# Attention and FP4 feed-forward in one kernel: earlier loads, pairwise deviations and a new order on four engines

## The diff under test

The row of biases is loaded on ScalarE's queue, ahead of its other two loads, instead of on SyncE's. The bias products stand ahead of the first turn of x. The denominators' opening product is split into one for each pair, placed in the two query banks, and issued at the start. The residual's epsilon becomes a column of PSUM that the variance sums along, so that GpSimd's addition falls away, and the deviations are computed by pairs. The Silu table is loaded just before the first silu. Twelve unread 16-bit products of 512 columns are added on TensorE: four and one in the start, two and five around the first turn of x1's scales. The lists of all four engines have a new order.

```diff
@@ SyncE
-            sp.wait_ge(bias_rows_zeroed, 1)
-            sp.dma_start(bias_rows[0:1, :], bias_row_in).then_inc(bias_row_loaded, 16)
@@ PSUM banks
-        den_columns = bank[7][:, 2 * P:2 * P + TILES * HEADS]
-        res_bank = (bank[0], bank[1], bank[2], bank[3])
+        den_columns = tuple(b[:, 2 * P:2 * P + PAIR * HEADS] for b in query_bank)
+        res_bank = (bank[0], bank[1], bank[3], bank[2])
@@ VectorE, functions
+            def invert_denominators(j):
+                dve.wait_ge(den_product, j + 1)
+                nc.vector.reciprocal(flat(pair(z, j)), den_columns[j]).then_inc(z_done, 1)
+            def place_eps(t):
...
+                nc.vector.memset(res_bank[t][:, P:P + 1], ATTN_EPS_COLUMN).then_inc(eps_placed, 1)
@@ VectorE, order
             weight_amax(UP)
+            rope_keys(0)
             weight_amax(DOWN)
+            rope_keys(1)
+            key_heads()
+            place_eps(0)
+            place_eps(1)
             weight_scales()
-            rope_keys(0)
-            key_heads()
-            rope_keys(1)
-            invert_denominators()
+            place_eps(2)
+            invert_denominators(0)
             widen_z(0)
+            mask_heads()
+            invert_denominators(1)
             widen_z(1)
-            mask_heads()
...
             times_gamma(1)
+            add_attention(0)
+            add_attention(1)
             weight_values(GATE)
-            add_attention(0)
+            x1_amax(0)
             times_gamma(2)
-            add_attention(1)
             times_gamma(3)
+            add_attention(2)
+            add_attention(3)
+            x1_ratio(0)
             weight_values(UP)
-            add_attention(2)
-            x1_amax(0)
-            x1_ratio(0)
-            add_attention(3)
+            x1_amax(1)
+            x1_values(0)
             weight_values(DOWN)
-            x1_values(0)
-            x1_amax(1)
             x1_ratio(1)
@@ GpSimd
-            def res_rstds(t):
-                here = slice(t, t + 1)
-                pool.wait_ge(res_var_done, t + 1)
-                nc.gpsimd.tensor_scalar(res_spread[:, here], res_var[:, here], 1.0, EPS_ATTN_LN, ALU.mult, ALU.add
...
+            def res_rstds(j):
+                pool.wait_ge(res_var_done, PAIR * (j + 1))
+                nc.gpsimd.tensor_tensor(pair(res_rstd, j), pair(res_var, j), pair(power, j), ALU.pow).then_inc(res_rstd_done, 1)
+            def x1_rstds(j):
+                pool.wait_ge(x1_var_done, PAIR * (j + 1))
+                nc.gpsimd.tensor_tensor(pair(x1_rstd, j), pair(x1_var, j), pair(power, j), ALU.pow).then_inc(x1_rstd_done, 1)
@@ ScalarE
+            def start_loads():
+                act.wait_ge(bias_rows_zeroed, 1)
+                act.dma_start(bias_rows[0:1, :], bias_row_in).then_inc(bias_row_loaded, 16)
+                act.dma_start(w_kv[:, :], w_kv_in).then_inc(w_kv_loaded, 16)
+                act.dma_start(pack[:, :], pack_in).then_inc(pack_loaded, 16)
+
+            load_gelu()
+            start_loads()
...
             keep_kv()
             weight_square(GATE)
-            widen_weight(DOWN)
-            nc.scalar.activation(table_probe[:, 1:2], power[:, 0:1], ACT.Silu)
             weight_square(UP)
             weight_scale_t(GATE)
             res_variance(0)
             res_variance(1)
-            weight_scale_t(UP)
...
-            x1_scale_t(0)
-            x1_square(0)
-            x1_variance(0)
             centre_x1(2)
             centre_x1(3)
+            x1_variance(0)
+            x1_square(0)
+            x1_scale_t(0)
             x1_variance(1)
+            load_silu()
+            silu_of(0)
+            x1_square(1)
             x1_scale_t(1)
-            x1_square(1)
             x1_variance(2)
+            silu_of(1)
             x1_variance(3)
@@ TensorE
+            def keep_warm_after_gate_values(n):
+                pe.wait_ge(w_t_done, GATE + 1)
+                keep_warm(n, grid_lane[w_lane[GATE]])
+            def open_denominators(j):
+                pe.wait_ge(vector_consts, 1)
+                nc.tensor.matmul(den_columns[j], ones[:, :], eps_z[:, :], start=True, stop=False, skip_group_check=True)
...
             keep_warm(WARM_UP)
+            open_denominators(0)
+            open_denominators(1)
+            keep_warm(4)
+            bias_keys_values(1)
+            bias_keys_values(0)
             turn_xn(0)
-            bias_keys_values(0)
-            bias_keys_values(1)
+            keep_warm(1)
             turn_xn(1)
+            project_queries(0)
             project_keys_values(0)
             project_keys_values(1)
-            project_queries(0)
-            open_denominators()
             project_queries(1)
-            turn_tables()
             sum_keys()
             keys_times_values(0)
-            denominators()
+            denominators(0)
             keys_times_values(1)
+            denominators(1)
+            centre_kv()
+            turn_z(0)
+            turn_tables()
             open_residual(0)
...
             weight_scale_turn(DOWN)
+            keep_warm_after_gate_values(2)
+            x1_scale_turn(0)
+            keep_warm_after_gate_values(5)
+            x1_grid(0)
             weight_grid(DOWN)
-            x1_scale_turn(0)
-            x1_grid(0)
             gate(0)
             up(0)
+            gate(1)
             x1_scale_turn(1)
-            gate(1)
+            x1_grid(1)
             up(1)
-            x1_grid(1)
```

More of the change, by code:

```diff
@@ L49 @@
 H_FLOOR = FP4_MAX * LEAST_SCALE
+ATTN_EPS_COLUMN = (EPS_ATTN_LN * CHANNELS) ** 0.5
 X_GUARDED = X_BLOCKS * GUARDED
@@ L105, in build @@
         power = sb("power", [P, TILES])
-        eps_z = sb("eps_z", [P, TILES * HEADS])
+        eps_z = sb("eps_z", [P, PAIR * HEADS])
         shift_tile = sb("shift_tile", [P, P])
@@ L136, in build @@
         res_var = sb("res_var", [P, TILES])
-        res_spread = sb("res_spread", [P, TILES])
         res_rstd = sb("res_rstd", [P, TILES])
@@ L188, in build @@
         gate_bank = (bank[0], bank[1])
-        up_bank = (bank[2], bank[3])
-        down_bank = (bank[0], bank[1], bank[2], bank[3])
-        warm_bank = bank[7]
+        up_bank = (bank[3], bank[2])
+        down_bank = (bank[0], bank[1], bank[3], bank[2])
+        warm_bank = bank[5]
         x_loaded = [sem(f"x_loaded{j}") for j in range(PAIRS)]
@@ L241, in build @@
         q_odd_done = sem("q_odd_done")
+        eps_placed = sem("eps_placed")
         res_product = sem("res_product")
         res_var_done = sem("res_var_done")
-        res_spread_done = sem("res_spread_done")
         res_rstd_done = sem("res_rstd_done")
@@ L380, in widen_z @@
                 last.then_inc(wide_z_done, 1)
+            def place_eps(t):
+                if t < PAIRS:
+                    dve.wait_ge(k_done, t + 1)
+                    dve.wait_ge(v_done, t + 1)
+                elif t == PAIRS:
+                    dve.wait_ge(k_heads_done, 1)
+                else:
+                    dve.wait_ge(q_z_done, 1)
+                nc.vector.memset(res_bank[t][:, P:P + 1], ATTN_EPS_COLUMN).then_inc(eps_placed, 1)
             def queries_over_den(j):
@@ L407, in add_attention @@
                 dve.wait_ge(res_gamma_done, t + 1)
-                dve.wait_ge(res_rstd_done, t + 1)
+                dve.wait_ge(res_rstd_done, t // PAIR + 1)
                 dve.wait_ge(x_beta_done, 1)
@@ L446, in hidden @@
                 dve.wait_ge(up_product, t + 1)
-                dve.wait_ge(x1_rstd_done, t + 1)
+                dve.wait_ge(x1_rstd_done, t // PAIR + 1)
                 nc.vector.scalar_tensor_tensor(out=h[:, t, :, 0:FP4_BLOCK],
@@ L478, in outputs, with zero_bias_rows, set_constants @@
                 nc.vector.tensor_tensor(y[:, t, :], down_bank[t][:, 0:P], x1[:, t, :], ALU.add).then_inc(y_done, 1)
[L480 to L484, removed]
+            def zero_bias_rows():
+                nc.vector.memset(bias_rows[:, :], 0.0).then_inc(bias_rows_zeroed, 1)
+            def set_constants():
+                nc.vector.memset(ones[:, :], 1.0)
+                nc.vector.memset(eps_z[:, :], EPS_Z / P)
+                nc.vector.memset(shift_tile[:, :], QK_SHIFT)
+                nc.vector.memset(floor_row[:, :], FLOOR_PART).then_inc(vector_consts, 1)
+            zero_bias_rows()
+            set_constants()
             in_stats(0)
@@ L503, in _ @@
             queries_over_den(1)
+            place_eps(3)
             even_queries(1)
@@ L524, in _ @@
             hidden_inverse(0)
+            x1_values(1)
             hidden_ratio(0)
-            x1_values(1)
             hidden(1)
@@ L530, in _ @@
             hidden_ratio(1)
-            hidden_values(0)
             hidden(2)
@@ L534, in _ @@
             hidden_inverse(2)
+            hidden_values(0)
             hidden_ratio(2)
-            hidden_values(1)
             hidden(3)
@@ L539, in _ @@
             hidden_inverse(3)
+            hidden_values(1)
             hidden_ratio(3)
```

(152 more changed lines are left out.)

18 lines of the change are left out of this document (3 added, 15 removed).

## The computation

```python
x = L0_attn_x                                   # (8, 512, 128) f32
h = layernorm(x)
q = gelu(h @ Wq.T + bq) + 0.21                  # 16 heads of 8
k = gelu(h @ Wk.T + bk) + 0.21
v = h @ Wv.T + bv
z = 1 / (q . mean_n(k) + 1e-6)                  # per head and token
kv = (rope(k) / sqrt(n)).T @ (v / sqrt(n))      # per head, 8 x 8
a = rope(q) @ kv * z + h
x = x + layernorm(a) * gamma + beta
u = layernorm(x)
g = fp4(u) @ fp4(w_gate).T                      # 352 hidden
y = fp4(u) @ fp4(w_up).T
out = x + fp4(silu(g) * y) @ fp4(w_down).T
# fp4: blocks of 16, scale = max|.|/6, rounded to the grid 0, .5, 1, 1.5, 2, 3, 4, 6
```

## The kernel as it stood

| What | Value |
|---|---|
| Median time (2 runs) | 55.04 us (54.91 to 55.17) |
| Profiled execution: its time / span of its slowest core | 54.57 us / 52.4 us |
| Spans of the 8 cores | 49.8 to 52.4 us |
| Granted TensorE clock, core by core | 0.900 to 0.967 |
| PE busy | 40.8 us (78%) |
| DVE (VectorE) busy | 29.6 us (57%) |
| ACT (ScalarE) busy | 21.0 us (40%) |
| POOL (GpSimd) busy | 16.4 us (31%) |
| Chain that ended last | PE 52%, ACT 14%, DMA 8%, POOL 7%, DVE 5% |

### One profiled run, no edit

The page is one execution under the profiler, slowest core; times in us unless marked ns, Lnnn a source line. Parts: engine busy times, 40 slices in busy tenths (PEclk is TensorE's granted clock), DMA queues, the critical chain, the costliest instruction groups (busy, mean ns, idle before and its releaser), DMA issues.

```text
span 52.4 us, 826 instructions; the slowest of 8 cores (49.8 to 52.4 us)
## 1 busy us (share of the span) xinstructions
PE 40.8 (78%) x248; PEld 28.7 (55%) x248; DVE 29.6 (57%) x88; ACT 21.0 (40%) x62; POOL 16.4 (31%) x44
## 2 busy tenths in 40 slices
PE   3990599999999998999543469999389889765920
PEld 1310253388899985999321446565137377745910
DVE  3457714941906299704799364004999998960620
ACT  3920110052792003999950930087064644133000
POOL 3205850049993000003985262007303030300000
PEclk9999999999999999999999655557999999999999
DMA  0492995000000000000000000000000000011011
GB/s 0 121 254 51 271 223 174 20 0 0 0 0 0 0 0 0 0 13 0 6 0 0 0 0 0 0 0 6 0 0 0 0 0 13 0 50 50 0 50 50
DMA packets 2262, 1.77 MB, mean 34 GB/s; under 512 B 209, under 2 KB 2258, under 8 KB 2258
## 3 DMA queue, kind: packets, MB, share of 16 engines
q1 hardware_dynamic: 1970, 1.51, 10.6%
q10 hardware_dynamic: 288, 0.21, 2.0%
HBM read 1.46 MB, written 0.26 MB: 33 GB/s over the span
## 4 chain that ended last, share of the span: by engine, by line
PE 52%; ACT 14%; DMA 8%; POOL 7%; issue 5%; DVE 5%; SPq 3%; ACTq 1%; DVEq 0%
DMA bias_rows<-in_bias_row 8%; PE bank L805 7%; PE bank L813 5%; POOL res_rstd L560 5%; PE bank L958 5%; PE bank L948 5%; PE bank L986 4%; PE bank L907 4%; PE bank L894 3%; ACT L745 2%; PE bank L839 2%; ACT h_scale_t L724 2%; PE bank L823 2%; PE bank L901 2%; PE bank L840 2%
## 5 line engine op out<-in xcount | busy, mean ns | idle before, releaser
L894 PE MATMUL bank<-floor_row,const-bfloat16-1.0 128*128 128x384 bf16 (+1 forms) x9 | 3.0, 332 | 3.0 <-ACT h_square L720 1.6
L948 PE MATMUL bank<-w_t,xq_t 128*128 128x352 f32 x8 | 4.5, 660 | 0.7 <-DVE xq_t L441 0.7
L448 DVE SCALAR_TENSOR_TENSOR h<-bank,x_rstd,silu 128x352 f32<-128x352 f32 x4 | 2.3, 581 | 4.1 <-ACT silu L715 3.9
L724 ACT ACTIVATE h_scale_t<-bank 128x384 f32<-128x384 f32 x4 | 2.0, 491 | 6.6 <-PE bank L907 6.6
L958 PE MATMUL bank<-w_t,xq_t 128*128 128x352 f32 x8 | 4.2, 622 | 0.0
L590 POOL COPY h_wide<-h_amax 128x352 f32<-128x352 f32 x4 | 1.9, 481 | 7.1 <-DVE h_amax L456 7.1
L805 PE MATMUL bank<-bias_rows,ones 128*128 128x512 f32 x4 | 3.8, 1094 | 0.3 <-DMA bias_rows<-in_bias_row 0.3
L565 POOL TENSOR_TENSOR x_rstd<-x_var,power 128x1 f32<-128x1 f32 x4 | 2.2, 550 | 5.4 <-ACT unread L700 5.4
L639 ACT COPY xn_t<-bank 128x256 f32<-128x256 f32 x2 | 0.7, 372 | 7.6 <-PE bank L799 7.6
L784 PE MATMUL bank<-const-bfloat16-1.0 128*128 128x512 bf16 x7 | 3.1, 624 | 0.8 <-PEq L1100 0.8
L894 PEld LDWEIGHTS bank<-floor_row,const-bfloat16-1.0 128*128 128x128 bf16 x9 | 0.9, 103 | 5.2 <-ACT h_square L720 3.1
(11 more groups left out here) (131 smaller groups left out, 115.9 us busy)
## 6 DMA issues: line engine op xcount, KB each, us to landing
w_ffn<-in_w_ffn SPq DMA_DIRECT2D x3, 192.0 KB, 5.7
x_in<-in_x SPq DMA_DIRECT2D x2, 128.0 KB, 2.7
rope<-in_rope SPq DMA_DIRECT2D x1, 256.0 KB, 5.7
out<-y SPq DMA_DIRECT2D x4, 64.0 KB, 1.5
w_kv<-in_w_kv ACTq DMA_DIRECT2D x1, 128.0 KB, 3.1
rows<-in_rows SPq DMA_DIRECT2D x1, 128.0 KB, 4.8
pack<-in_pack ACTq DMA_DIRECT2D x1, 80.5 KB, 4.3
bias_rows<-in_bias_row SPq DMA_DIRECT2D x1, 1.0 KB
```

The costliest lines, as they stand in the source:

```text
L448: nc.vector.scalar_tensor_tensor(out=h[:, t, :, 0:FP4_BLOCK], in0=up_bank[t % 2][:, 0:HIDDEN].rearrange("p (b k) -> p b k", k=FP4_BLOCK), ...
L724: nc.scalar.mul(h_scale_t[:, t], scale_lane[h_lane[t]][:, 0:HIDDEN_PAD], 1.0 / FP4_MAX).then_inc(h_scale_t_done, 1)
L894: nc.tensor.matmul(to[:, 0:n], nc.const_aps.tensor(1.0, [P, P], BF16), floor_row[:, 0:n], start=True, stop=False, skip_group_check=True)
L948: nc.tensor.matmul(gate_bank[t % 2][:, 0:HIDDEN], xq_t[:, t, :], w_t[:, GATE, 0:HIDDEN], start=True, stop=True).then_inc(gate_product, 1)
```

## A guess before measuring

The prediction took three stretches of the execution's chain to carry the time: 1.0 + 2.0 + 1.5 - 0.5 = 4.0, and 0.7 for the silu, so 55.04 - 4.7 = 50.3 us, between 48.6 and 52.2.

## Measured

The changed kernel takes 43.62 us (median of 11 runs) and the kernel before 54.86 us (median of 10 runs on the same chip).

What follows compares the result with a forecast made beforehand.

Steps and rivals of the forecast that it cites:

- the early silu: At the first silu on ScalarE: it no longer waits for all four variances, worth 0.7 us.
- the hidden stage: After 38 us: VectorE and TensorE fill this stretch as before, so nothing was counted.
- The start: Up to attention's end: the earlier bias row lets the bias products run ahead of x's turn; about 1.0 us.
- the middle: Before x1's scales: no Silu table load ahead of the variances, two deviation operations instead of eight; 2.0 us counted.
- Clock: From 28.3 to 34.9 us: seven unread products hold TensorE's clock in most cores; gate and up products and grids gain 1.5 us.
- Table load: Before the first silu on ScalarE: the Silu table's load returns there and costs perhaps 0.5 us.
- The forecast's worst case: Bias row no earlier, delaying all by 0.8; TensorE's clock falls; Silu table load wholly in the path with 1.5: 56.4 us.

## Afterwards

### Why the prediction was right in direction and 6.7 us off in size

The main cause of the 11.2 us is the new order of ScalarE, VectorE and TensorE from the first gate product on, which keeps TensorE from waiting and from losing its clock. With the old order put back there, and all else as changed, the kernel took 50.63 us instead of 43.62, 7.0 us more, at a clock of 0.927 to 0.965. Most of that is one place in ScalarE's list. With only the first two silus and their table load moved back behind the second pair's square, scales and variances, it took 48.66 us, 5.0 us more. These runs and the changed kernel's were not all on one chip; by their ratios to the kernel before the differences are 7.1 and 5.0 us.

The steps of the forecast that failed are therefore the early silu, priced at 0.7 us, and the hidden stage, put at nothing. The start and the middle were named rightly and sized too low.

**Start: 1.0 us forecast up to the end of attention, 1.94 us measured on the slowest core, 1.3 us in the median core.** The direction and the release by the bias row were right. The forecast took the bias products' 3.75 us as fixed; they took 2.00 us on the chain. It also started them at 5.2, where they started at 6.37, because the four unread products ahead of them took 1.71 us and the denominators' openings 0.69. Without the start's five unread products the bias products started at 4.48, and the time was 43.24 us: the earlier row and the order make this gain, and no run divides the two.

**Middle: 2.0 us forecast for the scales of x1, about 2.9 us measured.** TensorE turned x1's first scales at 23.45 instead of 28.30; of these 4.85 us the start had given 1.94. The mechanism was named (the Silu table's 1.28 us and six of eight small GpSimd operations leave the chain); its size was put too low, at 2.2 us less 0.2 for VectorE's order, and 2.2 is not the sum of its parts. The parts that it named come to 3.4: 1.28 for the table, and 3.52 us of GpSimd (24.33 to 27.85) less the two operations that are left (0.71 and 0.69). No run divides the measured 2.9 us between table, deviations and order.

**Clock: 1.5 us forecast, held by seven unread products.** The size was fair, but the products are not what holds the clock in the changed kernel. With the seven left out it took 43.62 us, the same as with them, at a clock of 1.000 in all cores. In the kernel before, the clock fell near 29.3 us, ahead of the gate products, behind 3 us in which TensorE was busy for 1.17 us, as it waited for x1's scales. In the changed kernel the scales come earlier and that stretch is shorter: without the seven products TensorE was busy there for 0.98 of 2.50 us, and the clock held. That the shorter stretch is the reason is read from these two traces, and no run isolates it. The twelve products in the kernel before, and nothing else, gave 53.68 us, 1 to 2.7 us less. They held the clock until the first hidden tile (3.47 us from the first gate product, instead of 4.94), but behind that tile's start TensorE was busy for only 0.69 of 2.60 us, the clock was 0.53 in the next 3 us, and from the first hidden tile to the last output tile it took 15.99 us instead of 14.44. TensorE's wait for the first hidden tile took the clock in two other runs: with the old order put back from the gate on it was 0.67 and 0.76 behind it, and with only the silus moved back TensorE was idle for 3.67 us and the next 3 us had 0.57. That is the lower of its two levels, 1.2 GHz, for most of the time. The Trainium skill ("TensorE: Matmul & The Clock Gate", Part 1: The HAM clock gate) says that the array's clock falls to half after idle time and comes back with activity. The trace of the run with the silus moved back agrees, with 0.57 behind the idle stretch and 0.86 in the 3 us after it; in the kernel before it fell though TensorE was only partly idle.

**Table load: a cost of 0.5 us forecast, none seen.** It ran from 25.39 to 26.67 and was done before the first gate product ended at 26.94; the silu followed at 26.98. The Trainium skill ("ScalarE: Activation LUTs", What ACT_TABLE_LOAD costs) has about 1283 ns for the load and 2.66 us for a whole switch. The trace has the 1.28 us, but from load to first silu only 1.40 us with the silus moved back (29.04 to 30.44), so the measurement decides here.

**The early silu: 0.7 us forecast, 2.1 us measured once the clock's part is taken off, and 5.0 us when it is put back; this is the step that failed most.** It was priced as the variances that the silu no longer waits for. But ScalarE works its list in order, and in front of the variances stood an idle time of 3.60 us for the second pair's scales, at the end of a loop over three engines: the turn waited behind gate and up products, at half the clock. From first gate product to first hidden tile the change took 3.53 us away (4.94 to 1.41 us); the forecast for clock, table and silu together was 1.7. With the clock held in the old order that stretch was 3.47 us, so the clock's part is 1.47 and the silu's 2.06. Putting the silus back behind the variances costs more than that, because the table load then stands in the way (1.5 us with its probe) and the idle time takes the clock from the hidden stage.

**Hidden stage: nothing forecast, 2.06 us measured.** "VectorE and TensorE fill the hidden stage after 38 as before" was wrong, since TensorE had gaps there. The page before has this for the products with which TensorE rounds (last field: how long they had waited for ScalarE's squares of the hidden ratios):

```profile
L894 PE MATMUL bank<-floor_row,const-bfloat16-1.0 128*128 128x384 bf16 (+1 forms) x9 | 3.0, 332 | 3.0 <-ACT h_square L720 1.6
```

The changed kernel has 0.3 us in place of the 1.6. With the old order behind the first hidden tile alone the kernel took 45.67 us, 2.0 us more than with the new one, at full clock in both.

The 7.0 us of the old order exceed the 5.6 us that the two traces show behind the first gate product (3.53 + 2.06) by 1.4 us. That excess is the clock behind the first hidden tile. Up to that tile the old order put back needs 4.84 us from the first gate product, the kernel before 4.94: what the table load adds there, the full clock gives back. Behind it they need 16.00 us at 0.67 and 0.76 of the clock, and 14.44 us at 0.99. The other 4.2 us of the gain come ahead of the first gate product, as in the median core (29.71 to 25.49 us); how they divide is read from the traces, 1.3 and 2.9 us there, not from a run.

The forecast's worst case, 56.4 us, cannot be rebuilt from the parts that it gives (0.8 and 1.5 us on top of 55.04), and none of its three events came: the bias row was there when TensorE reached its products, the clock held, and the table load cost nothing.

### What to carry to other kernels

On an engine that works a list in order, look at what the operation you want early stands behind, and at the idle time ahead of that: here the place of two silus and their table load was worth 5.0 us, while the two variances between took 0.7 us together (28.32 to 29.02 in the run with the silus moved back). Price a loop over several engines as a whole, with the clock that its idle time costs. Before products that nobody reads are added for the clock, look whether the rest of the change closes the gaps: here neither the five in the start nor the seven in the middle were worth anything when left out by themselves. In the old order all twelve moved the fall of the clock to the next gap and gave 1 to 2.7 us.

### What was not expected of the hardware

TensorE ran at half pace in the start while the profile's granted clock said 1.00. The seven products of 512 columns took 3.15 us, 0.45 us each, and five of the same kind later took 1.09 us, 0.22 us each. The durations of rows show the pace there, the clock column doesn't. The bias products are the same instructions at 3.75 us before and 2.00 us after. Before the change an idle time of 1.73 us stood between the seven products and the turn of x, and the bias products came behind that; after it there was none. The kernel before with unread products added, four of them in this idle time, had bias products of 1.88 to 1.96 us in all eight cores, against 2.80 to 3.75 without them, though up to 1.40 us of idle time was left there. So the added work brings the full pace earlier; whether by its amount or by the shorter idle time, no run divides.

TensorE kept its full clock through a stretch in which it was busy for 0.98 of 2.50 us, between full stretches, and lost it behind 3.67 us of idle time. In the kernel before it also lost it behind 3 us with 1.17 us of work, with no idle time longer than 1.57 us.
